# Scaling attention head outputs by inverse row sums after the value product, with new orders on all engines

**Profiler page.** The page is one execution under the profiler, slowest core; times in us unless marked ns, Lnnn a source line. Parts: engine busy times, 40 slices in busy tenths (PEclk is TensorE's granted clock), DMA queues, the critical chain, the costliest instruction groups (busy, mean ns, idle before and its releaser), DMA issues.

```text
span 350.2 us, 6056 instructions
## 1 busy us (share of the span) xinstructions
PE 304.9 (87%) x2132; PEld 280.7 (80%) x2132; DVE 303.7 (87%) x560; ACT 188.1 (54%) x455; POOL 112.1 (32%) x83
## 2 busy tenths in 40 slices
PE   1686379696999799999999899999998999999886
PEld 0585269695999689898999689988997889989774
DVE  4889969999689996999789978998799978996952
ACT  3745319485353557546463556655472756744721
POOL 0666924338118040232146130414063212312000
PEclk9989859899899999999999999999999999999999
DMA  8924130121000000000000000000000000000000
GB/s 234 328 82 123 60 120 1 62 84 38 0 2 1 0 2 29 4 3 1 0 0 0 0 0 30 0 0 0 0 0 0 0 0 30 0 0 0 2 0 30
DMA packets 12478, 11.06 MB, mean 32 GB/s; under 512 B 432, under 2 KB 11184, under 8 KB 12464
## 3 DMA queue, kind: packets, MB, share of 16 engines
q1 hardware_dynamic: 12464, 10.88, 10.3%
HBM read 9.83 MB, written 1.05 MB: 31 GB/s over the span
## 4 chain that ended last, share of the span: by engine, by line
DVE 54%; PE 30%; issue 10%; ACT 2%; DMA 1%; SPq 1%; DVEq 0%
DVE p L567 13%; PE banks L737 8%; PE banks L739 7%; PE banks L738 7%; DVE rot L542 7%; DVE rot L541 6%; DVE qt L543 6%; PE banks L828 3%; DVE pt_lo L573 3%; DVE ot_lo L584 2%; DVE hid L614 2%; DVE mag L604 2%; DVE neg_max L558 2%; DMA stage<-in_L_ffn_w_gate_dram 1%; DVE hid L590 1%
## 5 line engine op out<-in xcount | busy, mean ns | idle before, releaser
L294 POOL TENSOR_TENSOR qt<-qt,rot 128x512 f32<-128x512 f32 x32 | 41.6, 1302 | 115.5 <-DVE qt L543 115.5
L567 DVE TENSOR_SCALAR p<-p,row_inv 128x128 f32<-128x128 f32 (+1 forms) x128 | 59.4, 534 | 0.6
L374 ACT CAST pt_hi<-banks 128x512 fp32r<-128x512 f32 x48 | 27.1, 591 | 48.1 <-PE banks L828 48.1
L737 PE MATMUL banks<-xt_hi,wq_hi 128*128 128x256 f32 x128 | 38.4, 300 | 7.6 <-DVE hid L590 5.4
L828 PE MATMUL banks<-ident,p 128*128 128x128 f32 x192 | 28.9, 284 | 15.9 <-DVE p L567 9.4
L573 DVE TENSOR_TENSOR pt_lo<-banks,pt_hi 128x512 fp32r<-128x512 f32 x48 | 31.7, 684 | 11.9 <-ACT pt_hi L374 11.8
L828 PEld LDWEIGHTS banks<-ident,p 128*128 128x128 f32 x192 | 22.4, 145 | 20.2 <-DVE p L567 10.0
L367 ACT ACTIVATE p<-banks,neg_max 128x256 f32<-128x256 f32 x64 | 29.5, 482 | 14.7 <-DVE neg_max L558 14.7
L738 PE MATMUL banks<-xt_lo,wq_hi 128*128 128x256 f32 x128 | 37.3, 291 | 0.0
L739 PE MATMUL banks<-xt_hi,wq_lo 128*128 128x256 f32 x128 | 37.3, 291 | 0.0
L737 PE MATMUL banks<-wo_hi,ot_hi 128*128 128x256 f32 x128 | 36.5, 285 | 0.0
(11 more groups left out here) (114 smaller groups left out, 929.1 us busy)
## 6 DMA issues: line engine op xcount, KB each, us to landing
wd<-in_L_attn_w_aq_dram SPq DMA_DIRECT2D x4, 512.0 KB, 6.1
stage<-in_L_attn_w_ao_dram SPq DMA_DIRECT2D x3, 512.0 KB, 3.5
x_sb<-in_L_attn_x_dram SPq DMA_DIRECT2D x4, 256.0 KB, 5.3
stage<-in_L_ffn_w_gate_dram SPq DMA_DIRECT2D x2, 512.0 KB, 4.5
wd<-in_L_ffn_w_down_dram SPq DMA_DIRECT2D x1, 1024.0 KB, 4.8
out_dram<-x_sb SPq DMA_DIRECT2D x4, 256.0 KB, 2.1
wd<-in_L_attn_w_ak_dram SPq DMA_DIRECT2D x1, 512.0 KB, 4.3
p<-in_L_ffn_w_up_dram SPq DMA_DIRECT2D x1, 512.0 KB, 6.1
```

The lines of the kernel that those rows point to most:

```text
L294: pool.tensor_tensor(target, target, rot[:, i], ALU.add).then_inc(rope_done, 1)
L374: act.copy(pt_hi[:, j], tp[(5 * g + j) % 2].rearrange("p (h q) -> p h q", h=H)).then_inc(pt_hi_ready, 1)
L567: last = dve.tensor_scalar(p[:, h], p[:, h], row_inv[:, t, h:h + 1], None, ALU.mult)
L737: pe.matmul(out, left_hi, right_hi, start=start, stop=False, skip_group_check=shared)
```

**Old kernel.**

| stretch | length | TensorE | VectorE | ScalarE | GpSimd |
|---|---|---|---|---|---|
| 0 to 100 | 100 | 71.6 | 85.7 | 53.4 | 46.1 |
| 100 to 320 | 220 | 209.1 | 201.0 | 122.8 | 64.8 |
| 320 to 350 | 30 | 24.3 | 17.0 | 12.0 | 1.3 |

**Reference program.**

```python
xn = (x - mean) / sqrt(var + 1e-5)
# attention: 4 key/value groups x 4 heads, head size 128
q = einsum('bim,ghmd->bghid', xn, w_aq); k, v = ...   # k, v per group
q, k = rope(q) * 128**-0.25, rope(k) * 128**-0.25
s = einsum('bghid,bgjd->bghij', q, k) - 1e30 * (i < j)
p = softmax(s, axis=-1)
o = einsum('bghij,bgjd->bghid', p, v)
r = einsum('bghid,ghdm->bim', o, w_ao)
# feed-forward, hidden width 1024
h = silu(xn @ w_gate) * (xn @ w_up)
h = h where it is one of the two largest |h| of its four neighbours, else 0
out = x + r + h @ w_down
```

**Change tried.** P stays unscaled. The inverse row sums of a group (128 partitions x 8) are stored to DRAM and read back broadcast to all 128 partitions (512 KB); VectorE multiplies the transposed head outputs in PSUM by them into SBUF (`heads_t`), ScalarE rounds these, and GpSimd, no longer VectorE, makes their low parts. ScalarE's function tables are loaded by explicit instructions (three pairs of silu and exp loads per looped element). The weights pass through nine staging places in place of five and in a new order, and every engine's list of work is reordered, above all in finer steps.

```diff
-    STAGE, IN_WD_0, IN_WD_1, IN_P1, IN_MAG = range(5)
+    IN_STAGE, IN_WD_0, IN_WD_1, IN_INV_0, IN_INV_1, IN_MAG, IN_HID, IN_HEADS, IN_P1 = range(9)
...
+            def spread_inverses(it, g):
+                n = it * G + g
...
+                sp.wait_ge(inv_ready, n + 1)
+                sp.dma_start(inverse_rows[g % 2], row_inv[:, g % 2]).then_inc(inv_stored, 16)
+                sp.wait_ge(inv_stored, n * 16 + 16)
+                row = inverse_rows[g % 2].rearrange("q s -> (q s)").unsqueeze(0).broadcast_to([P, P * TT * H])
+                sp.dma_start(inv_row[:, g % 2].rearrange("p q s -> p (q s)"), row).then_inc(inv_loaded, 16)
...
+            def heads_low(it, g, tiles=range(TT)):
+                n = it * G + g
+                for t in tiles:
+                    pool.wait_ge(o_hi_ready, n * TT + t + 1)
+                    pool.tensor_tensor(ot_lo[:, t], heads_t[:, t], ot_hi[:, t].bitcast(F32), ALU.subtract
+                                       ).then_inc(o_ready, 1)
...
+            def heads_high(it, g, tiles=range(TT)):
+                n = it * G + g
+                for t in tiles:
+                    act.wait_ge(o_scaled, n * TT + t + 1)
+                    act.copy(ot_hi[:, t], heads_t[:, t]).then_inc(o_hi_ready, 1)
...
-            def divide_by_sums(n):
+            def invert_sums(it, g):
+                n = it * G + g
                 dve.wait_ge(p_exp, n * TT + 2)
-                dve.reciprocal(row_inv[:], row_sum[:]).then_inc(inv_ready, 1)
-                dve.wait_ge(inv_ready, n + 1)
-                for t, p in enumerate((p0, p1)):
-                    for h in range(H):
-                        last = dve.tensor_scalar(p[:, h], p[:, h], row_inv[:, t, h:h + 1], None, ALU.mult)
-                    last.then_inc(p_ready, 1)
...
+                dve.reciprocal(row_inv[:, g % 2], row_sum[:, g % 2].rearrange("p t h -> p (t h)")).then_inc(inv_ready, 1)
...
+            def scale_heads(it, g, tiles=range(TT)):
+                n = it * G + g
...
+                dve.wait_ge(inv_loaded, n * 16 + 16)
                 for t in tiles:
+                    dve.wait_ge(o_full, n * TT + t + 1)
+                    dve.tensor_tensor(heads_t[:, t], tp[(5 * g + 3 + t) % 2].rearrange("p (h q) -> p h q", h=H),
+                                      inv_row[:, g % 2].rearrange("p q (t h) -> p t h q", t=TT)[:, t], ALU.mult
+                                      ).then_inc(o_scaled, 1)
...
                     if j < 2:
-                        wait_count(pe, o_ready, n, TT, j + 1 - TT)
-                        pe.wait_ge(p_ready, n * TT + j + 1)
+                        wait_count(pe, o_scaled, n, TT, j + 1 - TT)
+                        pe.wait_ge(p_exp, n * TT + j + 1)
...
+            def after_batches():
+                compare_members(B - 1, 1)
+                maxima(B - 1, 3)
+                p_low(B - 1, 2, (0, 1))
+                keep_two_of_four(B - 1, 1)
+                invert_sums(B - 1, 3)
+                scale_heads(B - 1, 2, (0,))
```

More of the change, by code:

```diff
@@ L221, in last_in_place @@
         def last_in_place(k):
-            return [j for j in range(k) if PLACE_OF[j] == PLACE_OF[k]]
+            return [j for j in LOADS[:LOADS.index(k)] if PLACE_OF[j] == PLACE_OF[k]]
         def piece_loaded(eng, k):
@@ L250, in _, with store, load @@
         def _(sp):
-            sp.dma_start(x_sb[:, 0], x_view[0]).then_inc(x_loaded[0], 16)
-            for k in range(len(pieces)):
+            def spread_inverses(it, g):
+                n = it * G + g
+                if isinstance(n, int) and n < 2:
+                    pieces_gone(sp, (IN_INV_0, IN_INV_1)[n])
+                sp.wait_ge(inv_ready, n + 1)
[3 more added lines that the diff above has]
+                sp.dma_start(inv_row[:, g % 2].rearrange("p q s -> p (q s)"), row).then_inc(inv_loaded, 16)
+            def store(b):
+                sp.wait_ge(out_ready, b + 1)
+                sp.dma_start(out_view[bass.ds(b, 1)].rearrange("b p t m -> p (b t) m"),
+                             x_sb[:, bass.ds(b, 1)].rearrange("p b t m -> p (b t) m")).then_inc(out_stored, 16)
+            def load(k):
                 source, target, _, _, _ = pieces[k]
@@ L264, in _, with load_x @@
[L264 to L274, removed]
+            def load_x(b):
+                sp.dma_start(x_sb[:, b], x_view[b]).then_inc(x_loaded[b], 16)
@@ new lines, in load_identity, with load_tables, load_down @@
+            def load_identity():
+                sp.dma_start(ident[:], identity).then_inc(ident_loaded, 16)
+            def load_tables():
+                for table, source in ((cos_t[:], cos), (sin_t[:], sin), (causal_t, causal)):
+                    sp.dma_start(table, source).then_inc(const_loaded, 16)
+            def load_down():
+                pieces_gone(sp, IN_WD_0)
+                pieces_gone(sp, IN_WD_1)
+                sp.dma_start(wd[:], w_down.rearrange("(a p r) m -> p a r m", a=A, r=R)).then_inc(wd_loaded, 16)
@@ new lines, in first_batch @@
+            def first_batch():
+                load_x(0)
+                load(K_W)
+                load_identity()
+                load(O0_W)
+                load_tables()
+                load(Q0_W)
+                load(GATE0_W)
+                load(UP0_W)
+                load(V_W)
+                load_x(3)
+                load_x(2)
+                load(Q1_W)
+                load_x(1)
+                load(GATE1_W)
+                load(Q2_W)
+                load(UP1_W)
+                load(Q3_W)
+                load(O2_W)
+                spread_inverses(0, 0)
+                load_down()
+                load(O1_W)
+                spread_inverses(0, 1)
+                load(O3_W)
+                spread_inverses(0, 2)
@@ L275, in _, with batch @@
+            def batch(it):
+                spread_inverses(it - 1, 3)
+                spread_inverses(it, 0)
+                spread_inverses(it, 1)
+                spread_inverses(it, 2)
+                store(it - 1)
+            def after_batches():
+                spread_inverses(B - 1, 3)
+                store(B - 1)
+            first_batch()
+            with sp.Fori(1, B) as it:
+                batch(it)
+            after_batches()
             sp.wait_ge(out_stored, 16 * B)
@@ L317, in _ @@
[L317 to L323, removed]
-            with pool.Fori(1, B) as it:
[L325 to L329, removed]
+                pool.tensor_tensor(q1_lo, qt[:, :, P:T], q1_hi.bitcast(F32), ALU.subtract).then_inc(query_ready, 1)
@@ new lines, in heads_low, with first_batch @@
+            def heads_low(it, g, tiles=range(TT)):
[4 more added lines that the diff above has]
+                                       ).then_inc(o_ready, 1)
+            def first_batch():
+                split_lo(O0_W)
+                split_lo(Q0_W)
+                rotary_sums(0, 0)
+                split_lo(UP0_W)
+                rotary_sums(0, 2)
+                split_lo(Q1_W)
+                split_lo(Q2_W)
+                rotary_sums(0, 4)
+                split_lo(GATE1_W)
+                split_lo(O2_W)
+                split_lo(UP1_W)
+                rotary_sums(0, 6)
+                split_lo(Q3_W)
+                heads_low(0, 0)
+                split_lo(O1_W)
+                keys_low(0)
+                rotary_sums(0, 8)
+                queries_low(0, 3)
+                heads_low(0, 1)
+                split_lo(O3_W)
@@ new lines, in batch @@
+            def batch(it):
+                rotary_sums(it, 0)
+                heads_low(it - 1, 2)
+                rotary_sums(it, 2)
+                queries_low(it, 0)
+                keys_low(it)
+                rotary_sums(it, 4)
+                queries_low(it, 1)
+                heads_low(it - 1, 3)
+                rotary_sums(it, 6)
+                queries_low(it, 2)
+                heads_low(it, 0)
+                rotary_sums(it, 8)
+                queries_low(it, 3)
+                heads_low(it, 1)
@@ L332, in _, with after_batches @@
+            def after_batches():
+                heads_low(B - 1, 2)
+                heads_low(B - 1, 3)
+            first_batch()
+            with pool.Fori(1, B) as it:
+                batch(it)
+            after_batches()
         @block.scalar
@@ L367, in exponentials, with table_of, p_high @@
                         e = act.activation(p1[:, h], s1[:, h // 2, h % 2 * T:(h % 2 + 1) * T], ACT.Exp,
-                                           bias=neg_max[:, 1, h:h + 1], accum_out=row_sum[:, 1, h:h + 1])
+                                           bias=neg_max[:, 1, h:h + 1], accum_out=row_sum[:, g % 2, 1, h:h + 1])
                     e.then_inc(p_exp, 1)
-            def p_high(n, g, blocks=range(3)):
+            def table_of(name):
+                act.preload_act_table_set(name)
+            def p_high(it, g, blocks=range(3)):
+                n = it * G + g
                 for j in blocks:
@@ L375, in p_high @@
```

(216 more changed lines are left out.)

363 lines of the change are left out of this document (152 added, 211 removed).

**Estimate beforehand.** TensorE was taken to bound the kernel from the second batch element on, VectorE's order to pace the first. First element 9 plus 3 us, later elements 5, tail about 1: together 18 us, giving 336 us, range 325 to 347.

**Effect.** The kernel now needs 4.3% less time.

The changed kernel takes 337.9 us (median of 4 runs, 336.32 to 338.16) against 353.4 us before (352.32 to 355.46): ratio 0.957, 95% interval 0.953 to 0.961. The profiled execution has a span of 336.0 us against 350.2.

What follows compares the result with a forecast made beforehand.

Steps and rivals of the forecast that it cites:

- The forecast of the size there: First batch element: of 28 us of idle TensorE, 9 us taken back, with 3 us for the clock.
- The link to the clock: First batch element: less idling of TensorE keeps its granted clock high, worth 3 us.
- Its reason: First batch element: VectorE's order sets the pace; transposes of P no longer wait for a scaling of 4.3 us.
- The step that failed: Later batch elements: of 11 us of idle TensorE, 5 us taken back.
- The mis-sized term: VectorE's 32 multiplies of transposed head outputs, in the low parts' places: some 0.65 us each, 20.8 us.
- VectorE's total: Whole kernel: VectorE's busy time falls from 304 to about 245 us.
- GpSimd's 42 us of new work: Low parts of head outputs move to GpSimd at 1.3 us each, on an engine busy 112 of 350 us.
- The other side: Transfers land after the value products, VectorE blocks two or three us per group, near 360 us; slower by over 1%: 0.07.
- The end of the kernel: Tail: about 1 us gained, the trip through memory running beside transposes and value products.

Runs made afterwards that it cites:

- the first fit: New scaling in the old kernel's orders and weight places, VectorE scaling head outputs ahead of its products with silu: 356.5 us, ratio 1.014.

**Why the prediction was nearly right in its total, and wrong in one term.**

**Main cause: VectorE no longer scales P in the first batch element.** The kernel went from 353.4 to 337.9 us, and 13.6 of the 14.2 us between the profiled executions lie in the first element (88.0 to 74.5 us). With everything as before and only the three scalings of that element left out, the kernel took 338.1 us (351.6 beside it) and its first element 73.8. With the new scaling put into the old orders and the old weight places, the first element took 72.3 us. So neither the nine weight places nor the new loading order was needed for this gain. Nor do they and the new orders hold it alone: with P's scaling put back on top of the changed kernel, the first element took 88.9 us.

**The forecast of the size there was close.** The prediction took 9 us of TensorE's idle time and 3 us for the clock from the first element; the profiles have 10.8 us less idle and 2.7 us less busy time at a granted clock of 0.91 against 0.88. The link to the clock shows at the longest wait: before the change TensorE waited 5.0 us for the first scaling of P, and its granted clock was 0.50 (1.2 of 2.4 GHz) from 41 to 50 us and 1.00 again from 51 us on. That the total came out 2 us off is partly luck: the first element gave about 2 us more than was forecast and the rest about 5 us less.

**Its reason was half seen.** The prediction priced one scaling at 8 x 0.53 = 4.3 us, the mean over the kernel (by busy time, 59.4 us for 16 scalings, it is 3.7). The three in the first element took 9.6, 5.5 and 5.7 us, while GpSimd was busy for 9.0, 4.2 and 4.8 us in these same stretches, mostly making low parts of weights and rotated queries; one in a looped element took 2.35 us. One added wait, which holds three pieces of GpSimd's weight work back until the first scaling is done, brought that scaling from 9.64 to 2.95 us and the old kernel from 351.6 to 343.7 us. So over half of what the first element gained was to be had without the change. In the slow scaling, six of the eight instructions took 1.31 to 2.39 us, each ending just after one of GpSimd's six; the two with nothing beside them took 0.34 us. The Trainium skill, "SBUF — State Buffer", section "SBUF: two separate sides", says that some VectorE instructions (those in a two-port mode, or with two inputs in SBUF) and GpSimd's exclude each other on a shared pair of ports, which the one that starts first holds for its whole instruction. The trace agrees: the six slow instructions lasted about as long as the GpSimd instruction beside each (1.27 to 2.35 us).

**The step that failed: the later elements, 5 us expected, about 1 measured.** The mis-sized term is the multiply of the head outputs, priced at 0.65 us by the subtraction of the low part that it replaced. It took 1.15 us, 36.5 us in all and not 20.8. The old row read two contiguous inputs; the new multiply reads the broadcast inverses with a step of eight elements. Read one after another (which takes the inverses of other rows, so only the cost is measured), the multiply took 0.68 us, the kernel 331.8 us, and the looped elements 74.4 and 74.2 us where the changed kernel has 76.7 and 75.5. In that run the stretches after the first element are 2.3, 2.6 and 0.8 us shorter than in the old kernel, 5.7 together, where the forecast had 5 for the later elements and 1 for the end. The Trainium skill, same page, section "Door 1: The DMA port swizzle", says that float32 elements of SBUF can be read with a step of up to four at full rate, and further apart at a price. The two runs agree with the second half: at a step of eight 0.68 became 1.15 us. None has a step between one and eight.

**VectorE's total was missed for a second reason.** It was forecast at 245 us and came to 274.5. The multiply of the head outputs explains 15.7 us. Most of the rest is in VectorE's instructions on SBUF alone, which GpSimd's 32 new subtractions now run beside. Two of the comparison group of the feed-forward branch, before (mean ns of one behind the busy us):

```profile
L610 DVE TENSOR_TENSOR mag<-mag,beats 128x512 bf16<-128x512 bf16 x8 | 3.4, 425 | 0.3
L611 DVE TENSOR_TENSOR mag<-mag,beats 128x512 bf16<-128x512 bf16 x8 | 3.3, 418 | 0.0
```

and the same two in the changed kernel:

```profile
L741 DVE TENSOR_TENSOR mag<-mag,beats 128x512 bf16<-128x512 bf16 x8 | 10.1, 1266 | 0.3
L742 DVE TENSOR_TENSOR mag<-mag,beats 128x512 bf16<-128x512 bf16 x8 | 9.8, 1230 | 0.0
```

The prediction counted GpSimd's 42 us of new work against GpSimd's idle time only. Of these 16 instructions in the changed kernel, 13 have a GpSimd instruction beside them and take 1.37 to 1.51 us, and 3 have none and take 0.41 to 0.42; before the change none has one beside it, and all take 0.42 to 0.43. No run took GpSimd's new work away, so this is read from the traces.

**The other side didn't come.** The prediction's rival was that the trip through memory comes late. It takes 5.1 us a group, and no idle time of VectorE is put down to it, neither in the changed kernel nor with the new scaling in the old orders. But in these old orders the new scaling is no gain: in the old orders, fitted in at two different places, it took 356.5 and 362.5 us, slower than before (351.6 and 351.7 beside them). TensorE then waited for the head outputs' low parts (10.0 us over the looped and last elements in the first fit, 1.8 us in the changed kernel), and 12.1 us for the products with silu, which VectorE there makes behind the scaling. Scaling, rounding and subtracting now run through three engines, where rounding and subtracting ran through two. The reordering kept the later elements at 254 us where the first fit had 275 (82.2 + 82.3 + 110.1). The prediction gave the orders no term at all. The reverse holds too: with the scaling of P put back on top of the changed kernel it took 408.3 us. For the later elements scaling and orders are a pair, and a share for each alone can't be given.

**The end of the kernel** was forecast 1 us shorter and is 0.3 longer.

What stays open: what the nine weight places are worth with the new orders, and whether the hand-loaded tables matter; neither was tried alone.

**What to carry to other kernels.**

Before pricing an instruction that is to go or to stay, look at its rows in each stretch and not at its mean: 0.34 and 1.35 us of the same VectorE multiply of 256 columns stood in one trace, and the difference was GpSimd at work beside it. Price an instruction that is new by a row with the same access pattern; a row of the same shape was off by 0.5 us here, and that took most of the gain forecast for three elements. Where a step moves to another engine, the chain gets one hop longer; here the lists had to be put in order again before that was no loss.

**What the runs showed of the hardware that was not expected.**

- Eight VectorE multiplies (four of 128 and four of 256 float32 columns, SBUF to SBUF) took 2.95 us with one GpSimd instruction beside the first, and 9.64 us with six back-to-back beside the first six. Alone, one took 0.27 us at 128 and 0.34 us at 256 columns. VectorE instructions with an input in PSUM kept their 0.68 us beside GpSimd: the low parts of P have a mean of 681 ns after and 684 before, though GpSimd was busy for 152.7 us and not 112.1.
- A VectorE multiply of 512 float32 columns with one input in PSUM took 0.68 us with the SBUF input contiguous and 1.15 us with a step of eight elements.
- A 4 KB store and a 512 KB broadcast behind it landed in 1.4 and 3.7 us (medians of 16).
